# Wq and Wk multiplied as split parts, the second tokens asked for sooner, VectorE's order towards the first maximum, and low parts last in the values

### Which function is being tuned?

```python
q = layernorm(x) @ Wq.T
k = layernorm(x) @ Wk.T
v = layernorm(x) @ Wv.T
mask = adjacency.T
scores = where(mask, q @ k.T, -1e30)
attn = where(mask, softmax(scores, axis=1), 0.0)
x = x + attn @ v
x = x + gate * (gelu(layernorm(x)[routed] @ w1.T + b1) @ w2.T + b2)
```

### What was edited?

- Wq and Wk are split into high parts (ScalarE) and low parts (GpSimd for Wq, VectorE for Wk). A is computed as high by high, then low by high, then high by low, with N=256 in each matmul. Its two halves lie in two PSUM banks.
- The second pair of token tiles is asked for before the wait for Wq rather than behind it. VectorE makes the low part of A ahead of the second pair's normalisation, and the second transposes stand between the halves of the first queries.
- The first two score tiles are computed together, one half of the queries after the other.
- VectorE: statistics stand ahead of the running maximum in a step. The low part of pair 7 stands behind the last maximum of the block, that of pair 8 behind the mask of step 14. The first subtraction of the maximum stands ahead of that mask. The second low part of the second block's queries goes from step 11 to step 15.
- The values of a step (all but the first and the last of a block, and the very first) issue their four products with the high probabilities first, on `exp_hi_out` alone, and the two with the low probabilities behind them, on the low part.

```diff
@@ -145,6 +145,8 @@
         wqk = [slot(i).rearrange("p (k d) -> p k d", k=KC) for i in (12, 14)]
+        wqk_hi, wqk_lo = ([s[:, i].rearrange("p (k d) -> p k d", k=KC) for i in range(2)] for s in (pT_hi, pT_lo))
         norm_scratch = rest[:].rearrange("p t e -> p (t e)")
@@ -187,7 +189,7 @@
         q_ps, route_ps = (qr_ps[:, i * W:(i + 1) * W] for i in range(2))
-        a_ps = q_ps.rearrange("p (k b) -> p k b", k=KC)
+        a_ps = qr_ps[:].rearrange("p (k w) -> p k w", k=KC)[:, :, 0:B]
         rT_ps = route_ps.rearrange("p (k b) -> p k b", k=KC)
@@ -196,9 +198,9 @@
             if u < 2:
-                ps = (route_ps, shift_ps[:])[u]
+                ps = (max_ps[:], shift_ps[:])[u]
             else:
-                ps = attn_ps[u % 2] if u < 8 else (route_ps, q_ps)[u % 2]
+                ps = attn_ps[u % 2] if u < 9 else (route_ps, q_ps)[u % 2]
             return ps.rearrange("p (k b) -> p k b", k=KC)
@@ -221,6 +223,9 @@
         wv_moved = sem("wv_moved")
+        wqk_hi_out = sem("wqk_hi_out")
+        wq_split = sem("wq_split")
+        wk_split = sem("wk_split")
         a_ready = sem("a_ready")
@@ -378,9 +383,9 @@
             sp.dma_start(wqk[1], Wk.rearrange("(k p) d -> p k d", p=P)).then_inc(wqk_in[1], 16)
+            load_x(1)
             sp.wait_ge(wqk_in[0], 16)
-            load_x(1)
             load_x(2)
@@ -590,6 +595,9 @@
                 g.tensor_tensor(rstd1[:, pair], first_var[:, pair], minus_half[:, pair], ALU.pow).then_inc(first_rstd_made, 1)
+                if p == 0:
+                    pool.wait_ge(wqk_hi_out, 1)
+                    g.tensor_tensor(wqk_lo[0], wqk[0], wqk_hi[0], ALU.subtract).then_inc(wq_split, 1)
             group_norm(0)
@@ -644,26 +652,28 @@
-            def product_a(m):
-                for k in range(KC):
-                    mm = pe.matmul(a_ps[:, m], wqk[0][:, k, m * P:(m + 1) * P], wqk[1][:, k],
-                                   start=(k == 0), stop=(k == KC - 1))
-                mm.then_inc(a_ready, 1)
+            def product_a(q_part, k_part, start=False, stop=False):
+                for m in range(KC):
+                    for k in range(KC):
+                        mm = pe.matmul(a_ps[:, m], q_part[:, k, m * P:(m + 1) * P], k_part[:, k],
+                                       start=start and k == 0, stop=stop and k == KC - 1)
+                if stop:
+                    mm.then_inc(a_ready, 1)
...
                     pe.wait_ge(xn_by_act, 2 * u - 2)
-                if u in (8, 9):
-                    pe.wait_ge(q_split, parts_of_queries(1))
+                if u in (9, 10):
+                    pe.wait_ge(q_split, parts_of_queries(1) - (1 if u == 9 else 0))
                 at_least(pe, xnT_split, u - 1)
...
-            def query_part(blk, part):
+            def query_part(blk, part, between=None):
@@ -674,12 +684,14 @@
                                            (xnT_hi[:, k, cols], xnT_lo[:, k, cols]), k == 0, k == KC - 1)
+                    if i == 0 and between is not None:
+                        prep_turn(between)
                 mm.then_inc(q_ready, 1)
...
                 pe.wait_ge(xnT_split, part + 1)
-                query_part(0, part)
+                query_part(0, part, between=1 if part == 0 else None)
@@ -699,16 +711,6 @@
                 at_least(pe, masked, s - 1)
-                if s == 0:
-                    for i in range(2):
-                        pe.wait_ge(q_split, i + 1)
-                        cols = slice(i * B, (i + 1) * B)
-                        for k in range(KC):
-                            mm = split_product(score_ps[0][:, cols], (xnT_hi[:, k, 0:P], xnT_lo[:, k, 0:P]),
-                                               (q_wide(0)[0][:, k, cols], q_wide(0)[1][:, k, cols]), k == 0, k == KC - 1)
-                    mm.then_inc(scores_ready, 1)
-                    return
                 n = W // len(key_tiles(s))
@@ -718,6 +720,19 @@
+            def first_scores():
+                for i in range(2):
+                    pe.wait_ge(q_split, i + 1)
+                    cols = slice(i * B, (i + 1) * B)
+                    for s in range(2):
+                        keys = slice(s * P, (s + 1) * P)
+                        for k in range(KC):
+                            mm = split_product(score_ps[s][:, cols], (xnT_hi[:, k, keys], xnT_lo[:, k, keys]),
+                                               (q_wide(0)[0][:, k, cols], q_wide(0)[1][:, k, cols]), k == 0, k == KC - 1)
+                        if i == 1:
+                            mm.then_inc(scores_ready, 1)
             def turn_max(b):
@@ -742,8 +757,25 @@
                     pe.wait_ge(xn_split, tiles[0] // 2 + 1)
+                n = W // len(tiles)
+                if 0 < u < UNITS - 1 or h == 0:
+                    chans = [slice(k * P, (k + 1) * P) for k in range(KC)]
+                    probs = [slice(i * n, (i + 1) * n) for i in range(len(tiles))]
+                    pe.wait_ge(exp_hi_out, h + 1)
+                    for k in range(KC):
+                        for i, m in enumerate(tiles):
+                            high = pT_hi[:, h % 3, probs[i]]
+                            pe.matmul(attn_ps[k][:, 0:n], xn_hi[:, m, chans[k]], high, start=(h == 0), stop=False)
+                            pe.matmul(attn_ps[k][:, 0:n], xn_lo[:, m, chans[k]], high, start=False, stop=False)
+                    wait_probs(pe, h)
+                    for k in range(KC):
+                        for i, m in enumerate(tiles):
+                            mm = pe.matmul(attn_ps[k][:, 0:n], xn_hi[:, m, chans[k]], pT_lo[:, h % 3, probs[i]],
+                                           start=False, stop=False)
+                    mm.then_inc(values_done, 1)
+                    return
                 wait_probs(pe, h)
-                n = W // len(tiles)
                 for k in range(KC):
@@ -831,12 +863,13 @@
             pe.wait_ge(consts_made, 5)
-            for i in range(2):
-                pe.wait_ge(wqk_in[i], 16)
-            product_a(0)
+            pe.wait_ge(wqk_hi_out, 2)
+            product_a(wqk_hi[0], wqk_hi[1], start=True)
             prep_turn(0)
-            product_a(1)
-            prep_turn(1)
+            pe.wait_ge(wq_split, 1)
+            product_a(wqk_lo[0], wqk_hi[1])
+            pe.wait_ge(wk_split, 1)
+            product_a(wqk_hi[0], wqk_lo[1], stop=True)
             first_queries(0)
@@ -848,7 +881,9 @@
                     turn_max(b - 1)
-                if s < ALL:
+                if s == 0:
+                    first_scores()
+                if 2 <= s < ALL:
                     scores(s)
@@ -979,11 +1014,14 @@
+            for i in range(2):
+                act.wait_ge(wqk_in[i], 16)
+                copy(wqk_hi[i], wqk[i]).then_inc(wqk_hi_out, 1)
             prep_hi(0)
-            act.wait_ge(a_ready, KC)
+            act.wait_ge(a_ready, 1)
             a.activation(a_hi[:], a_ps, ACT.Copy, scale=TINY).then_inc(a_hi_out, 1)
+            xn_high(0)
             prep_hi(1)
-            xn_high(0)
             query_hi(0, 0)
@@ -1273,18 +1311,19 @@
             first_norm(0)
+            dve.wait_ge(wqk_hi_out, 2)
+            lo(wqk_lo[1], wqk[1], wqk_hi[1]).then_inc(wk_split, 1)
             statistics(2)
             statistics(3)
+            prep_lo(0)
             first_stats(1)
-            prep_lo(0)
-            first_norm(1)
             dve.wait_ge(a_hi_out, 1)
             v.scalar_tensor_tensor(out=a_lo[:], in0=a_ps, scalar=TINY, in1=a_hi[:], op0=ALU.mult, op1=ALU.subtract) \
                 .then_inc(a_split, 1)
-            statistics(4)
-            statistics(5)
+            first_norm(1)
+            for m in range(4, 7):
+                statistics(m)
             prep_lo(1)
-            statistics(6)
             statistics(7)
@@ -1506,12 +1545,15 @@
                     drop(b // 2 - 1)
-                if s % 2 == 0 and s >= 2 and 1 + s // 2 < UNITS:
-                    prep_lo(1 + s // 2)
+                pair = 1 + s // 2 if s % 2 == 0 and 2 <= s < TILES - 2 else None
+                pair_last = s in (UNITS - 1, SHIFT_AT)
+                if pair and not pair_last:
+                    prep_lo(pair)
                 h = s - SHIFT_AT
                 shift_here = 0 <= h < ALL and h % UNITS not in pool_shifts(h // UNITS)
-                shift_first = u == 0 and b % 2 == 0 or b == HALVES and u in (0, 2)
+                shift_first = u == 0 and b % 2 == 0 or b == HALVES and u in (0, 2) or h == 0
                 if shift_here and shift_first:
@@ -1522,8 +1564,15 @@
                     add_second((b - 3) // 2)
-                if s in (9, 11):
-                    query_lo(1, s // 2 - 4)
+                for m in (12 + 2 * s, 13 + 2 * s) if s < 3 else [15 + s]:
+                    if m < TILES:
+                        statistics(m)
+                if s == 9:
+                    query_lo(1, 0)
+                if s == SHIFT_AT:
+                    prep_lo(pair)
```

(7 more changed lines are left out.)

### What did one profiled run look like?

The page is one execution under the profiler, slowest core; times in us unless marked ns, Lnnn a source line. Parts: engine busy times, 40 slices in busy tenths (PEclk is TensorE's granted clock), DMA queues, the critical chain, the costliest instruction groups (busy, mean ns, idle before and its releaser), DMA issues.

```text
span 706.8 us, 11437 instructions
## 1 busy us (share of the span) xinstructions
PE 694.7 (98%) x4062; PEld 604.4 (86%) x4062; DVE 507.3 (72%) x961; ACT 341.4 (48%) x636; POOL 342.2 (48%) x334
## 2 busy tenths in 40 slices
PE   6989999999999999999999999999999999999998
PEld 5768888888888888888888888888989999999998
DVE  5996766767686688778778787777888554574745
ACT  3666353444443444443434434434466955565552
POOL 3858485745747365762748457474675400000000
PEclk9999999999999999999999999999999999999999
DMA  8101111120112102111111201122032722222111
GB/s 272 33 27 34 53 34 30 34 91 19 31 48 76 46 20 75 34 45 45 45 51 34 90 19 46 33 75 76 16 119 90 269 90 90 75 91 75 61 45 46
DMA packets 32073, 45.70 MB, mean 65 GB/s; under 512 B 3984, under 2 KB 17040, under 8 KB 32016
## 3 DMA queue, kind: packets, MB, share of 16 engines
q1 hardware_dynamic: 32016, 44.97, 20.0%
HBM read 31.33 MB, written 13.63 MB: 64 GB/s over the span
## 4 chain that ended last, share of the span: by engine, by line
PE 89%; DVE 5%; issue 2%; POOL 2%; ACT 1%; DMA 0%; SPq 0%; DVEq 0%; POOLq 0%
PE attn_ps L643 14%; PE attn_ps L644 13%; PE attn_ps L645 13%; PE score_ps L643 12%; PE score_ps L645 12%; PE score_ps L644 12%; DVE ring L1195 1%; POOL pT_lo L580 1%; PE max_ps L643 1%; PE max_ps L645 1%; PE max_ps L644 1%; PE shift_ps L643 1%; PE shift_ps L645 1%; PE shift_ps L644 1%; PE qr_ps L796 1%
## 5 line engine op out<-in xcount | busy, mean ns | idle before, releaser
L580 POOL TENSOR_TENSOR pT_lo<-ring,pT_hi 128x512 fp32r<-128x512 f32 x163 | 211.5, 1304 | 197.0 <-ACT ring L1004 196.9
L1003 ACT ACTIVATE pT_hi<-ring 128x512 fp32r<-128x512 f32 x169 | 106.2, 628 | 242.4 <-DVE ring L1309 221.8
L1195 DVE SCALAR_TENSOR_TENSOR ring<-edges_sb,score_ps 128x512 f32<-128x512 uint8 x169 | 115.7, 685 | 107.1 <-PE score_ps L645 98.1
L643 PE MATMUL score_ps<-qT_hi,xnT_hi 128*128 128x512 f32 (+1 forms) x470 | 167.8, 357 | 1.0 <-DVE ring L1195 0.5
L645 PE MATMUL score_ps<-qT_hi,xnT_lo 128*128 128x512 f32 (+1 forms) x470 | 166.0, 353 | 0.0
L644 PE MATMUL score_ps<-qT_lo,xnT_hi 128*128 128x512 f32 (+1 forms) x470 | 165.6, 352 | 0.0
L643 PE MATMUL attn_ps<-pT_hi,xn_hi 128*128 128x512 f32 (+1 forms) x364 | 141.9, 390 | 1.7 <-POOL pT_lo L580 1.6
L644 PE MATMUL attn_ps<-pT_lo,xn_hi 128*128 128x512 f32 (+1 forms) x364 | 136.8, 376 | 0.0
L645 PE MATMUL attn_ps<-pT_hi,xn_lo 128*128 128x512 f32 (+1 forms) x364 | 136.6, 375 | 0.0
L1004 ACT ACTIVATE ring<-ring 128x512 f32<-128x512 f32 x169 | 104.0, 615 | 0.0
L643 PEld LDWEIGHTS score_ps<-qT_hi,xnT_hi 128*128 128x128 f32 x470 | 88.3, 188 | 15.0 <-issue 1.6
(11 more groups left out here) (209 smaller groups left out, 1038.2 us busy)
## 6 DMA issues: line engine op xcount, KB each, us to landing
edges_sb<-in_edges SPq DMA_DIRECT2D x26, 256.0 KB, 2.7
xhatT_out<-r_sb SPq DMA_DIRECT2D x26, 256.0 KB, 2.3
edges_sb<-in_edges SPq DMA_DIRECT2D x13, 320.0 KB, 2.9
x<-in_x SPq DMA_DIRECT2D x13, 256.0 KB, 2.8
x_out<-x SPq DMA_DIRECT2D x13, 256.0 KB, 2.0
qT_hi<-xhatT_out SPq DMA_DIRECT2D x13, 256.0 KB, 2.7
qT_lo<-xhatT_out SPq DMA_DIRECT2D x13, 256.0 KB, 3.0
ring<-x_out SPq DMA_DIRECT2D x13, 256.0 KB, 5.2
```

The source lines that it names most:

```text
L580: g.tensor_tensor(pT_lo[:, h % 3], slot(h), pT_hi[:, h % 3], ALU.subtract).then_inc(probs_split, 1)
L643: pe.matmul(out_ps, lhs[0], rhs[0], start=start, stop=False)
L1003: a.activation(pT_hi[:, h % 3], slot(h), ACT.Exp, scale=1 / TINY).then_inc(exp_hi_out, 1)
L1195: v.scalar_tensor_tensor(out=slot(s), in0=edges_here, scalar=1.0, in1=score_ps[s % 2][:], op0=ALU.subtract, op1=ALU.add).then_inc(masked, 1)
```

### What were the times without the change?

| | before |
|---|---|
| median of 3 runs | 708.39 us |
| the profiled execution's own time | 708.6 us |
| its span in the profile | 706.8 us |
| TensorE matmul busy | 694.7 us (98%) |
| VectorE, ScalarE, GpSimd busy | 507.3, 341.4, 342.2 us |
| first score masked by VectorE (start) | 17.02 us |
| TensorE waited for the load of Wk | 5.3 us |
| TensorE waited for the low part of the probabilities | 1.6 us in 2 waits |

### Did it help?

New time over old: 0.9981, so close to no change.

| | before | after |
|---|---|---|
| median of 22 runs | 708.40 us (707.70 to 709.04) | 707.28 us (705.41 to 708.05) |
| ratio to before | | 0.9981, 95% interval 0.9974 to 0.9987 |
| the profiled execution | 708.6 us, span 706.8 | 706.64 us, span 704.8 |
| TensorE matmul busy | 694.7 us | 691.3 us |
| VectorE, ScalarE, GpSimd busy | 507.3, 341.4, 342.2 us | 507.9, 342.6, 343.4 us |

The account below looks back on a forecast made before the run. The prediction took VectorE as the limit ahead of the first values (9.83 of 10 us busy) and TensorE as full afterwards. Gains before the first values summed to 1.7 to 2.1 us, 1.9 from 708.39: 706.5 us, range 705.5 to 707.9.

Parts of the forecast that it names:

- TensorE never waits from about 50 us on, so the order of the values is worth nothing later.: Steady blocks: TensorE was read as 280.00 us busy in 280, so the values' new order should gain nothing there.
- The wait of 1.16 us for the first low probabilities goes.: First values: TensorE's wait of 1.16 us for the low probabilities should vanish, perhaps also a later one of about 0.4 us.
- The low part of A comes 1 us sooner.: Start: twelve split matmuls in about 1.5 us, against 2.05 us per plain half, should bring it about 1 us sooner.
- The first mask comes 0.2 us later.: Start: with normalisation and transposes moved, the second half of the queries and the first mask should come about 0.2 us later.
- VectorE loses two operations of 0.68 us towards the maximum, so it starts near 41.1 us.: First block's last maximum: two operations fewer on VectorE should start it near 41.1 us instead of 42.29.
- The first subtraction starts near 45.0 us, the first values near 48.5.: After the maximum: first subtraction near 45.0 us instead of 46.84, first values near 48.5 us instead of 50.20.
- The strongest way to be slower: Steady blocks: split values change TensorE's pace; 4 ns on each of some 1,000 matmuls ends near 710.5 us; slower 0.08.

### Why the prediction's number held and its reasons did not

The time, 707.28 us, lies in the range of 705.5 to 707.9 us, but by luck: the account behind it failed in its main step, and two errors nearly cancelled. The gain was expected ahead of the first values, where there was a loss; nearly nothing was expected behind them, where all of it came.

**Main cause.** The gain is the order of the values alone: high probabilities first, low ones last. With that order alone on the old kernel the time was 705.49 us, 2.9 us below 708.45 (0.39%, interval 0.26 to 0.53%). With everything else of the change and the old order it was 709.53 us, 1.1 us above. The whole change, 1.1 us below, is a gain and a loss together: beside the new order of the values, all the rest costs 1.8 us (705.49 to 707.28). The traces say the same: between the masks of steps 19 and 165 the changed kernel and the one with the new order alone gain 1.2 us on the one before, and the one with all but that order gains nothing (1.89 and 1.93 us behind). About 0.4 us of the 2.9 in the profile of that order alone come at 614 to 628 us and are not explained by it.

- "TensorE never waits from about 50 us on, so the order of the values is worth nothing later." Wrong, and it is the step that failed. The row read 280.00 us busy in 280, but busy time is drawn with modelled ends, 0.39 us for matmuls that start 0.23 us apart, and hides bubbles shorter than the overlap. In each steady block TensorE came to the values once just ahead of GpSimd's low part and lost about 0.12 us; between 60 and 460 us that makes 1.2 us, and 0.5 us more in the last block. The hint was there: in the kernel before, the weight loads of the values waited for the low part of the probabilities 11 times, 3.4 us in total; after the change such a wait is left once, of 0.8 us.
- "The wait of 1.16 us for the first low probabilities goes." Right for the order of the values alone: with it the first values started at 48.81 us instead of 50.20, and the mask of step 19 was 1.04 us sooner. In the whole change it had nothing to remove there: the low part was ready at 50.28 us, and TensorE did scores until the values started at 50.45. With all the rest and the old order it was the same (51.31 and 51.50 us).
- "The low part of A comes 1 us sooner." Wrong: 11.41 us instead of 10.56. Twelve split matmuls were priced at 1.5 us without a row for it; it is what they take 0.12 us apart, as later matmuls of this size start (12 x 0.12). They started 0.21 us apart or more and took 1.19, 1.20 and 1.05 us in three groups, against 2.05 and 1.91 us for the plain halves, and the first now waits for ScalarE's copy of Wk (0.63 us). With the plain product put back beside the old loads, the low part of A came at 10.78 us, with the split one at 10.76.
- "The first mask comes 0.2 us later." The direction was right, the size was off by a factor of ten: 2.19 us. Of these, 0.85 us were there at the low part of A (11.41 us instead of 10.56); the estimate had it 1 us sooner. The other 1.34 us lie between it and the mask: 7.80 us instead of 6.46, and 7.78 with the plain product and the old loads. They belong to the order, as far as the rows show: the second pair's normalisation stood at 9.46 us in a gap of VectorE, ahead of the low part of A; it now stands behind it, and so do, on TensorE, the second transposes behind half of the first queries. They start at 12.3 to 13.0 us instead of 10.24. No run put this order back alone.
- "VectorE loses two operations of 0.68 us towards the maximum, so it starts near 41.1 us." The lag of 2.19 us at the first mask shrank to 0.47 us at the block's last maximum (42.76 us), so 1.72 us were made good, about 0.3 more than forecast, but mostly elsewhere. The last four steps, where the two operations are gone, took 6.87 us instead of 7.45: 0.58 us, since VectorE was idle for 0.46 of them (before 0.06). The other 1.14 us came in the first nine steps, from an effect that the prediction put at nothing: with the statistics ahead of the running maximum, the maximum no longer stands directly behind the mask whose result it reads. Directly behind it, it started 0.70 to 0.73 us after the mask; with another operation between, each one of 0.68 us takes 0.59 to 0.61 us from start to start. This is read from the rows; no run changed it alone.
- "The first subtraction starts near 45.0 us, the first values near 48.5." They started at 47.02 and 50.45 us, about 2 us late. 1.7 us of that come with the late maximum. The reduction then stood behind the low part of pair 7, as said, and the small operation that follows it, on 4 elements per partition, took 1.01 us instead of 0.68: it ended at 46.28 us, when GpSimd's subtraction did (46.25).

The strongest way to be slower was put at TensorE's pace in the steady blocks with the split values; that pace stayed at 0.23 us a matmul. The loss was at the start.

### What carries over to other kernels?

An engine that reads 100% busy can still lose time to waits if the ends of its instructions are modelled: read start-to-start spacings and the waits of the weight loads before calling an order free. Where a product has operands that come at different times, issue first what needs only the early one; here that was worth 0.39% by itself. An operation moved out of a gap of its engine to behind a late one can cost what is saved elsewhere, here about 1.3 us against 1.7. And where an engine is full, try an independent operation between two that depend on each other: the nine steps in which that was done became 1.14 us shorter with the same operations. Try each part of such a change alone, as a gain and a loss of about the same size look like nothing.

### What did the runs show of the hardware?

- **TensorE's pace at the start.** 256-column matmuls started 0.21 us apart early on and 0.12 us apart later. 256 columns in 0.213 us is 1.2 columns per ns, the level of 1.2 GHz; the later pace belongs to 2.4 GHz. The granted clock reads 1.00 in all these stretches, so only the starts show it. Two executions with the same work up to 12.2 us changed pace at different times: at about 12.3 us in the changed kernel, after 15.1 us in the one with the old values' order. The first had its first mask 7.80 us behind the low part of A, the other 8.87. In the two runs with the split product and the old loads the half pace lasted until 15.5 us and the stretch was 8.98 and 8.88 us. So half pace in the queries cost 1.1 to 1.2 us. In the stretch from 5 to 8 us TensorE was busy 1.00 us in the changed kernel and 2.71 us before, where the queries were at full pace from 11.4 us. That the pace changes early in some executions and late in others may be why the runs of the changed kernel spread over 2.6 us and those of before over 1.3, but one profile of each kernel doesn't prove it. With TensorE kept busy from 2.05 us, all was at full pace by 8.64 us. The Trainium skill, page "TensorE: Matmul & The Clock Gate", section "Wait — 56ns, not 53.3ns?", says that a cold array starts matmuls of N columns exactly N/1.2 ns apart and a warm one N/2.4 ns and about 2.5 ns more. For 256 columns that is 213 and 109 ns; the first agrees with the 0.213 us here, and the later spacings of 0.113 to 0.118 us lie 4 to 9 ns above the second.
- **VectorE held by GpSimd.** Two normalisations on VectorE took 1.67 us beside GpSimd's subtraction of 1.27 us (5.62 to 6.89 us) and 0.73 us without it. The Trainium skill, page "SBUF — State Buffer", section "SBUF: two separate sides", says that VectorE, in certain of its operations, and GpSimd share a port pair that one instruction locks for its whole length; these rows agree, as does the operation on 4 elements per partition: it ended at 46.28 us where GpSimd's ended at 46.25, and before at 45.14 where GpSimd's ended at 45.10. With GpSimd's subtraction held back the kernel took 707.16 us against 706.90, but TensorE then waited 0.4 us for the low part of Wq.
- **VectorE behind its own result.** A running maximum directly behind the mask that it reads started 0.70 to 0.73 us after it; with an independent operation between, the 0.68 us operations start 0.59 to 0.61 us apart. That the dependence is the reason is inferred; all traces with the same order show the same spacing (17.8 to 18.0 us for the first nine steps with the old order, 16.68 with the new one), but no run tried it by itself.
- **A late semaphore costs twice.** Where the low part came just too late in the steady blocks, two successive starts were 0.30 us apart instead of 0.23 (90.80, 91.10 and 91.40 us).
- **Not explained.** Between 614 and 628 us the changed kernel and two of the others with the new values' order gained 0.4 us on the kernel before, with the same instructions: 256-column matmuls started about 0.114 us apart instead of 0.118. The other three with that order gained nothing there, but 0.6 us between 572 and 592 us, and the one with the old order gained 0.2 us near 580. So these stretches don't follow the order of the values. No run looked into it.
